# Another order of scan, adds, spreading and products in the attention chunks of a graph network

## The diff under test

In VectorE's loop the adds of steps 0 to 3, formerly interleaved with the tables, come behind the scan. In TensorE's loop the spreading comes straight behind the turned scores, then the scan is turned back (now a function of its own, formerly the head of `maxima`), then products 4 to 7. The weighing leaves out the steps that the last chunk doesn't have (it has 5 of 8), and its last weighing adds their counts to the semaphore.

```diff
-            def maxima(c):
-                b, k = c % 2, L * NCH + c
-                ten.wait_ge(scan_ok, k + 1)
+            def back(c):
+                ten.wait_ge(scan_ok, L * NCH + c + 1)
                 for n in range(2):
                     t = ten.transpose(B[7][:, EW + n * 8 * CH:EW + (n + 1) * 8 * CH], SC[:, n * P:(n + 1) * P],
                                       ident[0:8 * CH, 0:8 * CH])
                 t.then_inc(back_ok, 1)
+
+            def maxima(c):
+                b, k = c % 2, L * NCH + c
                 ten.wait_ge(d_ob[b], 16 * (L * NCH // 2 + c // 2 + 1))
                 ten.wait_ge(sb_ok, k + 1)
...
                 c_on, n_on, q_on = (0 <= k < NCH for k in (c, n, q))
+                if n_on:
+                    to_.load(n * CH)
                 if q_on:
                     scores(q)
                 if n_on:
-                    to_.load(n * CH)
+                    expand(n).then_inc(spread_ok, 1)
+                if q_on:
+                    back(q)
                 if c_on:
                     products(c, 4, 8).then_inc(pr_ok, 1)
-                if n_on:
-                    expand(n).then_inc(spread_ok, 1)
                 if q_on:
                     maxima(q)
                 if n_on:
...
-                for j in range(CH):
+                for j in range(steps_of(c)):
                     gm = block_at(gv_.at(c * CH + j))[:, :, 0:MSG].rearrange("p a (h c) -> p a h c", c=HW)
                     ex = EX[c % 2].rearrange("p (a s) h -> p a s h", a=2)[:, :, j, :].rearrange("p a (h o) -> p a h o", o=1)
                     vec.tensor_tensor(WG[:, j].rearrange("p a (h c) -> p a h c", c=HW), gm, ex.to_broadcast([P, 2, 8, HW]),
-                                      ALU.mult).then_inc(w_ok, 1)
+                                      ALU.mult).then_inc(w_ok, 1 + CH - steps_of(c) if j + 1 == steps_of(c) else 1)
...
-                weave(tables(n) if n_on else none(), chain(adds(c, 0, 4) if c_on else none(), across(q) if q_on else none()))
+                weave(tables(n) if n_on else none(), across(q) if q_on else none())
                 scan = ends(q) if q_on else none()
...
                 weave(islice(scan, 1))
+                weave(adds(c, 0, 4) if c_on else none())
                 weave(weights_of(n) if n_on else none(), scan)
                 late = adds(c, 4, 8) if c_on else none()
                 weave(islice(late, 1))
```

## What the kernel has to compute

```python
def gat_conv(x, src, dst, W, a_src, a_dst, b):
    h = (x @ W).reshape(N, HEADS, HEAD_DIM)
    alpha_s = jnp.einsum('nhc,hc->nh', h, a_src)
    alpha_d = jnp.einsum('nhc,hc->nh', h, a_dst)
    e = alpha_s[src] + alpha_d[dst]
    e = jnp.where(e > 0, e, NEG_SLOPE * e)
    m = jax.ops.segment_max(e, dst, num_segments=N)
    ex = jnp.exp(e - m[dst])
    denom = jax.ops.segment_sum(ex, dst, num_segments=N)
    alpha = ex / (denom[dst] + 1e-16)
    msg = h[src] * alpha[:, :, None]
    out = jax.ops.segment_sum(msg, dst, num_segments=N)
    return out.reshape(N, HEADS * HEAD_DIM) + b
h = gat_conv(x, src, dst, W1, a_src1, a_dst1, b1)
h = jax.nn.elu(h)
out = gat_conv(h, src, dst, W2, a_src2, a_dst2, b2)
```

## Baseline

| | us |
|---|---|
| time, median of 3 runs | 3239.6 |
| lowest and highest run | 3238.07 and 3253.53 |
| the profiled execution's own time | 3252.36 |
| span of its trace | 3250.6 |
| busy TensorE matmul / VectorE / GpSimd / ScalarE | 1869.6 / 1559.7 / 1402.1 / 926.4 |

### Its profile

One profiled execution on the slowest core, in us unless ns is written; L12 is line 12 of the kernel. 1 busy time (PEld: TensorE's weight loads), 2 busy tenths in 40 slices (PEclk: granted clock), 3 DMA queues, 4 the chain that ended last, 5 costly groups with the idle time before them and its releaser, 6 DMA issues.

```text
span 3250.6 us, 37834 instructions
## 1 busy us (share of the span) xinstructions
PE 1869.6 (58%) x10306; PEld 1530.2 (47%) x10306; DVE 1559.7 (48%) x5038; ACT 926.4 (28%) x2028; POOL 1402.1 (43%) x1415
## 2 busy tenths in 40 slices
PE   7998344453467999624443444454344454444599
PEld 6887132332367999613332333343233333333377
DVE  4200132322386555625555555565455555555854
ACT  4444576673013444320110110113111111011432
POOL 1000756666502444254555555514555455553143
PEclk9999576666668999866777776777676677677699
DMA  5444555564228999643333333313333343332000
GB/s 214 192 192 194 187 170 191 186 201 142 78 74 290 352 354 349 226 133 105 117 115 112 117 116 112 117 49 115 105 114 114 111 119 115 110 114 88 1 14 27
DMA packets 207423, 473.88 MB, mean 146 GB/s; under 512 B 33230, under 2 KB 100370, under 8 KB 200750
## 3 DMA queue, kind: packets, MB, share of 16 engines
q0 software_dynamic: 63520, 179.35, 19.6%
q1 hardware_dynamic: 112878, 190.07, 16.4%
q10 hardware_dynamic: 30816, 101.99, 8.7%
HBM read 367.19 MB, written 104.90 MB: 145 GB/s over the span
## 4 chain that ended last, share of the span: by engine, by line
PE 30%; another core or an unknown queue 29%; DVE 25%; issue 10%; DVEq 3%; DMA 1%; POOL 1%; ACT 0%; ACTq 0%; SPq 0%; POOLq 0%
PE banks L421 8%; PE banks L1209 7%; DVE arena L1606 3%; DVE arena L1694 3%; PE banks L1221 3%; PE banks L802 2%; DVE arena L816 2%; DVE arena L1659 2%; DVEq L696 2%; DVE X L825 1%; DVEq L699 1%; PE banks L1375 1%; DVE xn L1618 1%; PE banks L2113 1%
## 5 line engine op out<-in xcount | busy, mean ns | idle before, releaser
L1416 POOL DMA_INDIRECT arena<-ht,srcT x784 | 781.5, 997 | 741.7 <-DVE arena L1694 443.4
L774 POOL DMA_INDIRECT arena<-tr,idx1T x392 | 375.2, 957 | 395.0 <-DMA tr<-arena 207.9
L802 PE MATMUL banks<-arena 128*128 x884 | 267.4, 463 | 337.0 <-DVE arena L816 207.7
L1523 PE MATMUL banks<-arena,XT 128*128 128x264 f32 x884 | 353.5, 489 | 182.9 <-DVE arena L1606 77.2
L802 PEld LDWEIGHTS banks<-arena 128*128 128x128 f32 x884 | 198.4, 233 | 406.0 <-issue 374.9
L1511 PE MATMUL banks<-arena 128*128 128x25 bf16 x896 | 32.6, 182 | 592.7 <-issue 592.7
L1524 PE MATMUL banks<-arena,XT 128*128 128x264 f32 x884 | 325.9, 456 | 0.0
L1694 DVE TENSOR_TENSOR arena<-arena,nrmT 128x528 f32<-128x528 f32 x448 | 312.8, 701 | 20.3 <-ACT nrmT L1472 18.9
L1523 PEld LDWEIGHTS banks<-arena,XT 128*128 128x128 f32 x884 | 201.8, 241 | 241.1 <-issue 126.4
L1511 PEld LDWEIGHTS banks<-arena 128*128 128x128 bf16 x896 | 28.6, 104 | 598.9 <-issue 598.9
L825 DVE TENSOR_TENSOR X<-X,banks 128x256 f32 x221 | 92.0, 416 | 414.8 <-remote 372.3
(11 more groups left out here) (364 smaller groups left out, 3282.0 us busy)
## 6 DMA issues: line engine op xcount, KB each, us to landing
arena<-in_L_ffn_w_dram SPq DMA_DIRECT2D x195, 512.0 KB
tr<-arena SPq DMA_DIRECT2D x50, 1024.0 KB, 3.9
XT<-otd ACTq DMA_DIRECT2D x52, 512.0 KB
arena<-ohd ACTq DMA_DIRECT2D x52, 512.0 KB
arena<-dld ACTq DMA_DIRECT2D x28, 512.0 KB
otd<-arena ACTq DMA_DIRECT2D x28, 512.0 KB
ohd<-arena ACTq DMA_DIRECT2D x28, 512.0 KB
arena<-ht,srcT POOLq DMA_INDIRECT x784
```

The costliest lines, as they stand in the source:

```text
L774: pool.indirect_dma_start(Gr[:, o:o + D], None, TR, bass.IndirectOffsetOnAxis(ap=idx1T[:, q:q + 1], axis=0)).then_inc(d_g[b % NG], 16)
L802: mm = ten.matmul(B[n][:, 0:D], OHr[:, n, h, :], Gr[:, h * D:][:, bass.ds(o, D)], start=(h == 0), stop=(h == 1))
L1416: pool.indirect_dma_start(Gall[:, o:o + ROW], None, HT[L], bass.IndirectOffsetOnAxis(ap=srcT[:, q:q + 1], axis=0)).then_inc(d_g[b % NG], 16)
L1523: ten.matmul(B[n][:, 0:MSG], OH[b][:, 2 * j, :], WG[:, j, 0, :], start=True, stop=False)
```

## Expected

The prediction took VectorE's serial chunk in both attention layers as the bound, with its wait at the first use of the spread values. 138 - 22 + 4 = 120 us off 3239.6 us gave 3120 us, range 2880 to 3255.

## On the chip

Change in run time: -1.6%.

| | before | after |
|---|---|---|
| time, median of 8 runs (us) | 3243.88 | 3194.10 |
| ratio, 95% interval | | 0.9839 (0.9824 to 0.9854) |
| span of the profiled execution (us) | 3250.6 | 3191.9 |
| busy VectorE / TensorE matmul (us) | 1559.7 / 1869.6 | 1576.7 / 2000.5 |

A forecast was written before the change was run, and what follows sets the result against it.

The forecast's parts named there:

- plain wait: At VectorE's first use of the spread values: 2.46 us a chunk waiting for TensorE's spreading, 138 us over 56 chunks, removed.
- long wait: VectorE's one large idle stretch, at the first use of the spread values in both attention layers: 559.5 us over 56 chunks.
- The first late add may wait 0.4 us for products 4 to 7: VectorE's first late add, 2.7 us after the first use, may wait for TensorE's later products: 22 us given back.
- unexplained part of the long wait: At the first use of the spread values: 537.8 us without a nameable releaser; beyond 2.46 us a chunk, tied to the gathers.
- the forecast's slower side: Gather run's end wakes VectorE, nothing gained; late adds at low TensorE clock cost 1 us a chunk: 3295 us, slower 0.15.
- Three weighings fewer in each last chunk: VectorE's weighing in each layer's last chunk: three weighings of 701 ns fewer, 4 us saved.
- the low end, 2880 us: If the first use's long wait arises only because VectorE falls idle during gathers, more of 537.8 us goes; no chance given.

## Review

### Why the prediction was wrong

**The main cause.** The kernel became 1.6% faster (ratio 0.9839) because the pauses between GpSimd's runs of gathers became shorter: 443.4 us in all before, 383.1 us after (48 pauses), while the runs themselves took 1005.1 and 1005.6 us; the spans of the two traces differ by 58.7 us. The plain wait that the forecast took away was not the gain, and most of the long wait that left its place came back at two others.

**Where the gain comes from.** While GpSimd gathers, TensorE's signals to VectorE arrive late, up to the end of the run of gathers and some 2.5 us beyond. Before the change VectorE was held at the first use of the spread values, in one chunk from 1596.48 to 1610.24 us, about 2 us after the last gather. Only the weighings behind that point make room in the ring, and the next run began 7.4 us after VectorE went on (1617.68). After the change the spreading stands ahead of products 4 to 7 in TensorE's order, and its signal is late by a median of 2.0 us instead of 10.2 us. VectorE forms the softmax weights in what was idle time, is held at the first late add, and the next run begins 4.8 us after it goes on (1606.66 to 1611.45). That the spreading ends earlier in a run is not the reason: with TensorE's new order alone it ended a median of 10.4 us into a run, 10.2 us in the kernel before, and its signal was 3.6 us late.

That the gathers hold the signals is shown by two runs. With the gathers cut off once the ring was full, TensorE's signals came on time (median 0.01 us), and the kernel before took 2780.48 us instead of 3266.47 us. With rows an eighth as wide and as many gathers the time stayed at 3269.88 against 3270.74 us: it isn't their bytes.

**What takes most of it back.** The wait at the first use fell by 376.4 us; the adds wait 240.9 us more (251.5 against 10.6 us) and the scan turned back 58.7 us more. Of the 226.2 us at the first late add 188.3 us lie behind the modelled end of products 4 to 7: it is again a held signal, now theirs. The other 37.9 us lie ahead of it, where the products themselves are late. Without gathers the order is a plain loss: the changed kernel with the gathers cut off took 2925.95 us, 145 us more than the kernel before with the same cut; a chunk went from 17.6 to 20.4 us, with a median of 4.0 us of wait at the first late add. There TensorE had no work for 4.56 us before the spreading and was granted half its clock (0.50) for it and most of the products; in the old order it had been idle for 2.59 us and kept the full clock. How much of the outcome the low clock costs where gathers run is not shown.

**The steps of the forecast, one by one.**

- "The plain wait for the spreading, 2.46 us a chunk or 138 us, is removed." The wait went, but it was not the gain. The 2.46 us came from the very last chunk; with gathers cut off the wait is 1.8 us in most chunks, 111.2 us in all, and it fell to 10.3 us. In the full kernel 376.4 us left this place, since it had held most of the gathers' wait too.
- "The first late add may wait 0.4 us for products 4 to 7, 22 us in all." This step failed. The add waited 226.2 us in all, against 0.3 us before. The forecast let the unexplained part of the long wait stay at the first use; it moved on with the order, and 188.3 us of it came to this add. The 0.4 us had also been summed from matmuls at the full clock; at half the clock, without gathers, the wait was 4.0 us a chunk. The low clock stood only in the forecast's slower side, at 1 us a chunk.
- The scan turned back was given no wait. It took 58.7 us more.
- "Three weighings fewer in each last chunk, 4 us": 442 weighings instead of 448, 3.7 us less of them.
- "More of the 537.8 us goes if the wait arises only because VectorE falls idle during a run" (the low end, 2880 us, for which no sum was given) is refuted: in the chunk told above VectorE worked until 1599.21 us in the middle of a run and then waited 7.45 us for a signal all the same. The 195.9 us without a named releaser at the adds are the same wait in its new place.
- "The end of the gather run wakes VectorE, so nothing is gained" (the slower side, 3295 us) had the right fact and the wrong conclusion: what VectorE does ahead of the held signal counts.

**Which part did it.** With TensorE's new order alone the ratio was 0.9886 (0.987 to 0.9903); with VectorE's new order alone it was 1.0102 (1.0085 to 1.0119), slower, since later adds 0 to 3 made products 4 to 7 later and these the spreading. VectorE's part is worth something only behind TensorE's. With four weighings ahead of the first late add as well, the ratio was 0.9715 (0.9697 to 0.9734); part of that was gained behind the last gathers, where no signal is held (142.9 us fell to 125.5 us), so it bears out the account only in part.

What stays open: why a run of gathers delays TensorE's signals. GpSimd's issue and the number of rows gathered were not separated, and whether the matmuls themselves end late or only their signals do, the trace cannot say.

### What to carry to other kernels

A wait that no row explains need not go away when its neighbours are reordered; here most of it moved to the next signals asked for. So ask which work can be put ahead of such a signal, and price what comes behind it. Take the price of matmuls from a stretch with the idle time before them that the new order will give, not from a busy stretch: here, without gathers, the same work took 9.3 us behind a gap of 4.56 us and 5.4 us behind one of 2.59 us. And a chunk at the edge of a loop, where the disturbing traffic has stopped, tells what an order costs by itself: four such chunks in the trace of the kernel after already showed 20.4 us against 17.7 us.

### What the hardware showed that was not expected

In runs of gathers issued by GpSimd, TensorE's semaphore updates came up to 12 us and more after the modelled end of the matmul; without gathers, 0.01 us. The number of bytes made no difference (1,088 or 128 per row). How far a run has gone does not decide it alone: with VectorE's order alone, products that ended 12.7 to 12.9 us into a run of 16 gathers gave their signal 0.2 to 0.3 us late in 10 of 11 cases, and the spreading behind them, 13.1 to 13.3 us into it, gave its own 9.6 to 9.9 us late. VectorE's work that needed no fresh signal of TensorE's, the adds and the tables among it, ran on beside the same gathers, an add in 0.42 to 0.43 us, and of 89 updates by VectorE and ScalarE deep in the runs one was late by more than 0.5 us. So it is TensorE's signals that are held.
